# MoE experts in tiles of 256 rows, first product transposed, first weight loaded and split per tile

**Profiler page.** One profiled execution on the slowest core, in us unless ns is written; L12 is line 12 of the kernel. 1 busy time (PEld: TensorE's weight loads), 2 busy tenths in 40 slices (PEclk: granted clock), 3 DMA queues, 4 the chain that ended last, 5 costly groups with the idle time before them and its releaser, 6 DMA issues. The chain is left out here.

```text
span 1409.9 us, 28854 instructions
## 1 busy us (share of the span) xinstructions
PE 1247.9 (89%) x9370; PEld 1019.9 (72%) x9371; DVE 833.3 (59%) x2005; ACT 685.1 (49%) x1449; POOL 411.1 (29%) x530
## 2 busy tenths in 40 slices
PE   7768988899997599999999867899899999995998
PEld 3235665789897466666666557899688888885998
DVE  5548888454544667777787445569444444443666
ACT  3357766463634156666666632357433333332543
POOL 1127766331312010111110013667111111112762
PEclk9978888899999699999999977799999999998999
DMA  8134432100001443344333035667112221223654
GB/s 288 44 139 171 175 136 91 46 0 0 0 0 37 79 100 93 78 99 101 77 93 92 3 108 186 235 224 270 46 62 64 67 63 63 67 65 112 204 198 146
DMA packets 91089, 145.35 MB, mean 103 GB/s; under 512 B 12811, under 2 KB 69183, under 8 KB 88691
## 3 DMA queue, kind: packets, MB, share of 16 engines
q1 hardware_dynamic: 80387, 116.54, 27.0%
q0 software_dynamic: 9984, 27.28, 6.1%
q10 hardware_dynamic: 624, 0.32, 0.1%
HBM read 86.45 MB, written 31.59 MB: 84 GB/s over the span
## 5 line engine op out<-in xcount | busy, mean ns | idle before, releaser
L1352 DVE TENSOR_REDUCE c_mx<-c_s 128x2 f32<-128x512 f32 x256 | 164.3, 684 | 73.6 <-PE c_s L1475 73.6
L1275 ACT ACTIVATE c_probs<-c_t 128x512 f32<-128x512 f32 x256 | 138.9, 595 | 8.7 <-PE c_t L1497 5.9
L2214 POOL DMA_DIRECT2D d_z_in<-d_z_rows x69 | 37.7, 547 | 249.1 <-issue 249.1
L2241 DVE TENSOR_TENSOR de_zt_lo<-de_zt_ps,de_zt_hi 128x256 fp32r<-128x256 f32 x71 | 30.1, 424 | 103.8 <-ACT de_zt_hi L2223 103.8
L2233 ACT ACTIVATE de_gt_hi<-de_gt_ps 128x512 fp32r<-128x512 f32 x71 | 42.4, 597 | 93.7 <-PE de_gt_ps L2292 93.7
L1475 PE MATMUL c_s<-c_kt,c_qt 48*128 48x256 f32 x512 | 64.5, 331 | 26.3 <-DVE c_mx L1352 26.1
L2228 ACT ACTIVATE de_g<-de_h_ps 128x512 f32<-128x512 f32 x71 | 42.5, 599 | 90.1 <-PE de_h_ps L2286 90.1
L918 ACT ACTIVATE b_g_full<-b_hid,b_b 128x512 f32<-128x512 f32 x64 | 44.2, 691 | 86.1 <-PE b_hid L34 71.5
L693 DVE SCALAR_TENSOR_TENSOR a_c_mat<-a_qk,a_decay 128x384 f32<-128x384 f32 x128 | 65.9, 550 | 30.9 <-PE a_qk L790 25.3
L1803 POOL DMA_INDIRECT d_z_rows<-d_w_hi,dr_pos_i x64 | 68.9, 1076 | 43.2 <-DVE dr_pos_i L1952 24.8
L32 PE MATMUL de_y_ps<-d_w_hi,de_gt_hi 128*128 x284 | 80.1, 282 | 1.4 <-DVE de_gt_lo L2246 1.4
(11 more groups left out here) (365 smaller groups left out, 4147.3 us busy)
## 6 DMA issues: line engine op xcount, KB each, us to landing
a_mb<-a_maxima SPq DMA_DIRECT2D x16, 1024.0 KB, 4.8
d_z_in<-d_z_rows POOLq DMA_DIRECT2D x71, 128.0 KB, 2.3
d_y_rows<-de_ys SPq DMA_DIRECT2D x71, 128.0 KB, 1.8
c_kt<-c_k_hi SPq DMA_DIRECT2D x64, 128.0 KB, 3.2
c_qt<-c_q_hi SPq DMA_DIRECT2D x64, 128.0 KB, 3.3
d_zt_kept<-d_w_hi SPq DMA_DIRECT2D x32, 256.0 KB, 2.4
d_w_hi<-d_zt_kept SPq DMA_DIRECT2D x16, 512.0 KB, 4.6
d_w_lo<-in_w SPq DMA_DIRECT2D x16, 512.0 KB, 7.8
```

What stands on the lines that cost most here:

```text
L1275: act.activation(probs[h % PR][:], t_ps[k][:], ACT.Exp).then_inc(exp_done, 1)
L1352: dve.tensor_reduce(mx[n % 2][:, :, k, p:p + 1], s_ps[h % SB][:], AX.X, ALU.max).then_inc(max_done, 1)
```

**Starting point.**

| | us |
|---|---|
| time, median of 3 runs | 1411.2 (1406.9 to 1411.93) |
| the profiled execution's own time | 1411.45 |
| its span | 1409.9 |
| busy in the span: TensorE, VectorE, ScalarE, GpSimd | 1247.9, 833.3, 685.1, 411.1 |
| busy from 1000 to 1300 us: TensorE, VectorE, ScalarE, GpSimd | 281.73, 122.31, 104.19, 41.43 |
| granted clock of TensorE from 1000 to 1300 us, share of full speed | 0.98 |
| busy from 900 to 1000 us: TensorE, VectorE, ScalarE, GpSimd | 88.56, 72.74, 56.19, 64.76 |
| one split of an expert's weight in the routing stage: ScalarE cast, VectorE subtraction | 1.086, 1.218 |
| one load of an expert's weight (512 KB), issue to landing, median | 7.8 |

**Task.**

```python
def fake_quant_weight(w, bits=BITS):
    qmax = 2.0 ** (bits - 1) - 1
    scale = jnp.max(jnp.abs(w)) / qmax
    wq = jnp.clip(jnp.round(w / scale), -qmax - 1, qmax) * scale
    return w + jax.lax.stop_gradient(wq - w)
...
def _L1_ffn_ref(x, router_w, router_b, w1, b1, w2, b2, sw1, sb1, sw2, sb2):
    # 4096 tokens, D = 256, H = 512, E = 8 experts, 2 of them per token, S = 2 shared experts
    sh = gelu(jnp.einsum('nd,sdh->snh', xf, sw1) + sb1[:, None, :])
    shared_out = (jnp.einsum('snh,shd->nd', sh, sw2) + sb2.sum(0)) / S
    gates = xf @ router_w + router_b
    topv, topi = jax.lax.top_k(gates, TOP_K)
    probs = jax.nn.softmax(topv, axis=-1)
    comb = jnp.einsum('nke,nk->ne', jax.nn.one_hot(topi, E, dtype=xf.dtype), probs)
    h = gelu(jnp.einsum('nd,edh->enh', xf, w1) + b1[:, None, :])
    y = jnp.einsum('enh,ehd->end', h, w2) + b2[:, None, :]
    moe_out = jnp.einsum('ne,end->nd', comb, y)
    return (shared_out + moe_out).reshape(B, L, D)
```

**Patch.** The expert stage goes through 39 tiles of 256 rows. The first product is made with the hidden units on the partitions: the weight's blocks are the stationary operand and 256 rows the moving one, so the hidden tile needs no transpose; its bias is added by ScalarE's GELU, which is run twice for each 128 hidden units (full, and rounded to the high part). The first weight of a tile's expert, with its bias behind it, is loaded for that tile, cast on GpSimd and subtracted on VectorE, two tiles ahead; the first two tiles' weights are prepared at the end of routing. The second weights are still split in routing. Each region gets 256 rows of zeros behind it (18 indirect writes instead of nine). The LoRA maximum is broadcast on VectorE, turned by TensorE, and reduced on VectorE.

```diff
-        PAIR_TILES = TOP * TILES + E - 1
+        PAIR_TILES = TOP * TILES // T + E - 1
...
-    LOADED = ((1, (0, 1)), (0, (0, 1, 2, 3)), (1, (6, 7)), (0, (4, 5, 6, 7)), (1, (2, 3, 4, 5)))
-    LOAD_AT = (2, 4, 8, 9, 11)
+    LOADED = ((6, 7), (4, 5), (0, 1), (2, 3))
+    LOAD_AT = (1, 3, 5, 7)
...
-            for e in range(E + 1):
-                pool.indirect_dma_start(z_rows, bass.IndirectOffsetOnAxis(ap=pad_i[:, e:e + 1], axis=0), zeros[:],
-                                        None).then_inc(padded, 16)
+            for t in range(T):
+                for e in range(E + 1):
+                    pool.indirect_dma_start(z_rows, bass.IndirectOffsetOnAxis(ap=pad_i[:, t, e:e + 1], axis=0), zeros[:],
+                                            None).then_inc(padded, 16)
...
-    ORDER = (("turn", 0), ("first", 1), ("turn_in", 2), ("second", 0))
+    HR, AHEAD = 4, 2
+    ORDER = (("load_w", 3), ("begin", 1), ("split_w", 2), ("load", 4), ("turn_in", 2), ("first", 1), ("second", 0))
...
+            def load_w(i, u):
+                if prepared(i):
+                    return
+                after(sync, w_lo_done, i - 3)
+                e = sync.value_load(M.tiles_at[:, 0, bass.ds(i, 1)], min_val=0, max_val=E - 1)
+                sync.dma_start(w_raw[u][:], w1_in[bass.ds(e, 1)].rearrange("e p f -> p (e f)")).then_inc(w_loaded[u], 16)
...
+            def split_w(i, u):
+                if prepared(i):
+                    return
+                alone(pool, w_loaded[u], before_last(i, u), passed)
+                alone(pool, gelu_lo, KF * (i - 1), passed)
+                pool.tensor_copy(bias[u][:], w_raw[u][:, KD * FF:KD * FF + KF]).then_inc(w_hi_done, 1)
+                pool.tensor_copy(w_hi[u][:], w_raw[u][:, 0:KD * FF]).then_inc(w_hi_done, 1)
...
+            def gelu(i, u, m):
+                act.wait_ge(hid_done, KF * i + m + 1)
+                after(act, gelu_lo, KF * (i - 1) + m + 1)
+                if m == 0:
+                    after(act, y_done, i - 1)
+                act.activation(g_full[:, m, :], hid[m][:, 0:TOK], ACT.Gelu, bias=bias[u][:, m:m + 1]).then_inc(gelu_full, 1)
+                act.activation(g_hi[u][:, m, :], hid[m][:, 0:TOK], ACT.Gelu, bias=bias[u][:, m:m + 1]).then_inc(gelu_hi, 1)
...
+            def split_w(i, u):
+                if prepared(i):
+                    return
+                dve.wait_ge(w_hi_done, 2 * (i - 1))
+                dve.tensor_tensor(w_lo[u][:], w_raw[u][:, 0:KD * FF], w_hi[u][:], ALU.subtract).then_inc(w_lo_done, 1)
...
+            def hidden(i, u, m):
+                after(pe, gelu_hi, KF * (i - 1) + m + 1)
                 for c in range(KD):
+                    cols = slice(FF * c + P * m, FF * c + P * (m + 1))
+                    mm = three_passes(pe, hid[m][:, 0:TOK], (w_hi[u][:, cols], w_lo[u][:, cols]),
+                                      (zt_hi[u][:, c, :], zt_lo[u][:, c, :]), c == 0, c == KD - 1)
+                mm.then_inc(hid_done, 1)
...
-            pipeline(pe, S.PAIR_TILES, ORDER, {"turn": turn, "first": first, "turn_in": turn_in, "second": second})
+            pipeline(pe, S.PAIR_TILES, ORDER, {"begin": begin, "turn_in": turn_in, "first": first, "second": second})
```

The LoRA maximum, in `mlstm_gates`:

```diff
-            def largest(i):
-                pool.wait_ge(amax_done, i + 1)
-                pool.partition_all_reduce(amax[:, i:i + 1], amax_rows[:, i:i + 1], P, RMAX).then_inc(amax_all, 1)
...
+                dve.wait_ge(amax_done, i + 1)
+                dve.tensor_copy(amax_wide[:], amax_rows[:, i:i + 1].broadcast_to([P, P])).then_inc(amax_wide_done, 1)
...
             def scales(i):
+                dve.wait_ge(amax_turned, i + 1)
+                dve.tensor_reduce(amax[:, i:i + 1], spare_ps[:, 0:P], AX.X, ALU.max).then_inc(amax_all, 1)
...
+            def turn_amax(i):
+                pe.wait_ge(amax_wide_done, i + 1)
+                pe.wait_ge(delta_kept, 2 * PIECES)
+                after(pe, amax_all, i)
+                pe.transpose(spare_ps[:, 0:P], amax_wide[:], ident[:]).then_inc(amax_turned, 1)
...
                 if n >= 1:
                     query_part(n - 1)
+                if n in (1, 4):
+                    turn_amax(0 if n == 1 else 1)
                 turn(n)
```

More of the change, by code:

```diff
@@ L1683, in moe_route @@
         zt_in = [M.w2_hi[:, 2 + u].rearrange("p m d -> p (m d)").rearrange("p (k c t) -> p k c t", k=2, c=KD) for u in range(2)]
[L1684 removed]
+        w1_hi, w1_lo = sb("w1_hi", [P, KD, FF], F32R), sb("w1_lo", [P, KD, FF], F32R)
         rw_raw = sb("rw_raw", [P, KD, E])
@@ L1753, in _ @@
             for at in (0, S.BIAS_LO):
-                sync.dma_start(b_raw1[at:at + NE, :], b1_rows).then_inc(bias_loaded, 16)
                 sync.dma_start(b_raw2[at:at + NE, :], b2_in).then_inc(bias_loaded, 16)
             def load_expert(group):
[L1758 to L1763, removed]
+                if group == 0:
+                    sync.wait_ge(ready, 8)
+                for e in LOADED[group]:
+                    sync.dma_start(M.w2_lo[:, e].bitcast(F32), w2_in[e]).then_inc(weights_loaded[group], 16)
             def keep(r):
@@ L1786, in _ @@
                     load_expert(LOAD_AT.index(h))
+            sync.wait_ge(tables_done, 1)
+            for u in range(2):
+                e = sync.value_load(M.tiles_at[:, 0, u:u + 1], min_val=0, max_val=E - 1)
+                sync.dma_start(M.e_raw[u][:], w1_in[bass.ds(e, 1)].rearrange("e p f -> p (e f)")).then_inc(M.e_loaded[u], 16)
             for u in range(2):
@@ L1855, in hidden, with split @@
                 act.activation(g_hi[n % 2][:, m, :], hid[(n * KF + m) % HR][:, 0:TOK], ACT.Gelu, bias=b1[:, E, m:m + 1]).then_inc(gelu_hi, 1)
[L1857 to L1863, removed]
+            def split(e):
+                group = [e in experts for experts in LOADED].index(True)
+                act.wait_ge(weights_loaded[group], 32)
+                if e < 2:
                     for u in range(2):
@@ L1886, in _ @@
                     if (h, m) in SPLITS:
-                        split(*SPLITS[h, m])
-            for e in LOADED[4][1]:
-                split(4, e)
+                        split(SPLITS[h, m])
+                    if (h, m) in FIRST_TILES:
+                        split_first(FIRST_TILES[h, m])
+            split(3)
             act.wait_ge(diff_done, GROUPS)
@@ L1952, in rank @@
                 dve.tensor_copy(pos_i[:, TOP * GT * g:TOP * GT * (g + 1)], here.rearrange("p t k -> p (t k)")).then_inc(pos_done, 1)
-            chain = Chain(dve, last, 40)
+            chain = Chain(dve, last, 48)
             chain.begin(0)
@@ L2013, in probabilities, with split, split_first @@
                 chain(dve.tensor_tensor(second, first, den[:], ALU.mult))
[L2015 to L2018, removed]
+            def split(e):
+                dve.wait_ge(split_hi, ALL_SPLITS.index(e) + 1)
+                dve.tensor_tensor(M.w2_lo[:, e], M.w2_lo[:, e].bitcast(F32), M.w2_hi[:, e], ALU.subtract).then_inc(split_lo, 1)
+            def split_first(u):
+                dve.wait_ge(first_hi, 2 * (u + 1))
+                dve.tensor_tensor(M.e_lo[u][:], M.e_raw[u][:, 0:KD * FF], M.e_hi[u][:], ALU.subtract).then_inc(split_lo, 1)
             def prepare_biases():
@@ L2161, in _, with moe_experts, one @@
             output(CHUNKS - 1)
-def moe_experts(nc, S, M, ident, passed, z_rows, y_rows):
-    E, KD, KF, FF, D = S.E, S.KD, S.KF, S.FF, S.D
-    ORDER = (("turn", 0), ("first", 1), ("turn_in", 2), ("second", 0))
+def moe_experts(nc, S, M, ident, passed, w1_in, z_rows, y_rows):
+    E, KD, KF, FF, D, T, TOK = S.E, S.KD, S.KF, S.FF, S.D, S.T, S.TOK
+    HR, AHEAD = 4, 2
+    ORDER = (("load_w", 3), ("begin", 1), ("split_w", 2), ("load", 4), ("turn_in", 2), ("first", 1), ("second", 0))
     with ExitStack() as ctx:
+        def one(name, shape, dt=F32):
+            return ctx.enter_context(nc.sbuf_tensor(f"de_{name}", shape, dt))
@@ L2171, in sb, with ps @@
         def sb(name, shape, dt=F32):
-            return [ctx.enter_context(nc.sbuf_tensor(f"de_{name}{u}", shape, dt)) for u in range(2)]
-        def ps(name, shape):
-            return [ctx.enter_context(nc.psum_tensor(f"de_{name}{u}", shape, F32)) for u in range(2)]
+            return [one(f"{name}{u}", shape, dt) for u in range(2)]
+        def ps(name, shape, count):
+            return [ctx.enter_context(nc.psum_tensor(f"de_{name}{u}", shape, F32)) for u in range(count)]
         sem = cleared_semaphores(nc, ctx, "de_")
-        z = M.z_in
+        z, w_raw, w_hi, w_lo, bias = M.z_in, M.e_raw, M.e_hi, M.e_lo, M.e_bias
@@ new lines, in moe_experts @@
+        g_full = one("g_full", [P, KF, TOK])
+        g_hi, g_lo = sb("g_hi", [P, KF, TOK], F32R), sb("g_lo", [P, KF, TOK], F32R)
+        ys = sb("ys", [P, T, D])
+        hid, zt_ps, y_ps = ps("hid", [P, 512], HR), ps("zt_ps", [P, KD, TOK], 2), ps("y_ps", [P, T, D], 2)
+        z_loaded, w_loaded = [sem(f"z_loaded{u}") for u in range(2)], [sem(f"w_loaded{u}") for u in range(2)]
```

(100 more changed lines are left out.)

138 lines of the change are left out of this document (60 added, 78 removed).

**Estimate beforehand.** TensorE was taken to bound the expert stage. 1411 us less 30 there, plus 4 lost at the end of routing, less 4 in the gates stage, gave 1381 us, 8 times in 10 between 1367 and 1398.

**Outcome.** The edit saved 2.9% of the run time.

| | before | after |
|---|---|---|
| time, median of 10 runs, us | 1411.56 (1405.94 to 1417.62) | 1370.74 (1367.72 to 1374.78) |
| profiled execution, its time and its span, us | 1411.45, 1409.9 | 1367.8, 1365.9 |

The ratio of after to before is 0.971 (95% interval 0.9689 to 0.9732): 41 us less. The profiled execution of the kernel after is near the fastest of its ten, so the spans of the two traces differ by 44 us.

The account below looks back on a forecast made before the run.

Parts of the forecast that it names:

- A step of 6.1 us of work, 6.4 with the loop's overhead: Expert stage, TensorE per 256 rows: 3.2 and 0.5 us removed, 2.8 added, 3.0 and 0.3 kept; two old tiles 8.1.
- The 30 us of the expert stage: Expert stage: 71 old tiles take 283.7 us; 39 steps of 6.4 take 250, plus about 4 to fill and drain.
- The prices of single matmuls: Expert stage, TensorE: a 512-column matmul is followed after 0.22 us, a 256-column one after 0.11 to 0.12 us.
- VectorE and ScalarE stay behind TensorE: Expert stage: VectorE with its added split at about 4.6 us a step, ScalarE about 3.5, both behind TensorE.
- The feared chain over the load: Expert stage: load landing after 7.8 us, cast and subtraction set the step; 304 us, about 1431 in all; slower overall 0.07.
- Four us lost at the end of routing: End of routing: nine more GpSimd pads at 1.27 us push first input load to about 998, first transpose to about 1001.
- Four us won in the gates stage: Gates stage: VectorE's 5.83 us wait for GpSimd's rstd goes, first maximum waits for TensorE's order; 4 us saved.

**Why the prediction was right, and where a size was off.**

The prediction was 1381 us, 1367 to 1398; measured were 1370.74 us. The direction held, and so did the reason, that TensorE's work bounds the expert stage. Two sizes were off and partly cancelled: the expert stage gained 42.8 us where 30 were forecast, and the hand-over from routing to the experts cost 8.6 us where 4 were.

**The main cause.** TensorE bounds the expert stage, before and after, and its time for 256 rows became 1.80 us shorter (8.11 to 6.31 us a step). With the work that the change took away put back into the new kernel (eight transposes and four 256-column bias matmuls a step) the step was 1.39 us longer, 7.70 us, and the kernel took 1426.5 us. The rest was idle time of the old kernel: at the end of each round of its loop, two tiles, TensorE's sequencer branches back and at once reads a tile's expert number from a table, and TensorE runs out of work meanwhile. With that read, and its like in the other tile of the round, taken out of the old kernel two tiles took 0.45 us less (8.11 to 7.65 us) and the kernel 1395.9 us. Together that is 1.84 us, all of the 1.80 and 0.04 more. Against the shorter step stand the larger tiles: 39 steps of 256 rows are 3.5 more than 71 halves make, 22 us. In the traces the stage, from its first transpose to the first matmul of the combination, fell from 305.7 to 262.9 us.

**A step of 6.1 us of work, 6.4 with the loop's overhead, against 8.1 measured for two old tiles.** The step measured 6.31 us, so the size was near, but the working had not found what was saved. By the prediction's own prices the old work is 7.0 us (3.2 + 0.5 + 3.0 + 0.3) and the new 6.1, only 0.9 less; the other 0.8 came from setting a sum with 0.3 us of overhead against a measured time that held 1.1 us which the prices did not explain. Of those 1.1 us, 0.45 were the gap at the branch, some 0.4 the removed transposes and bias matmuls, which cost 1.39 and not about 1.0 us, and the rest, some 0.25, lies at least in part in the second product and the input transposes, which are dearer in both kernels (3.11 and 0.36 us in the new one, forecast 3.0 and 0.3). That the total came so near is in part luck.

**Why the new loop has no gap.** In the old kernel TensorE's sequencer takes 1.5 us from the branch to the first matmul addressed by the table read behind it, and the work ahead of that read lasts 1.1 us. Leaving out a table read ahead of the branch (1409.7 us) or moving the branch to where another read follows it (1411.9 us) changed nothing. The new loop has the branch 2.0 us ahead of the end of its step and no table read directly behind it, and no idle time of TensorE is marked there. That this order is what hides the branch in the new kernel is argued from the trace; no run put a read behind the new branch. In the trace of the old kernel the branch itself takes 215 ns in the median on TensorE's sequencer, and 45 to 56 ns on those of the other engines. The Trainium skill, Advanced Engine Details and Errata, Control Flow Timing, gives about 108 ns for a compare-and-branch; the measured times differ from it both ways.

**The 30 us of the expert stage.** They were 283.7 us less 39 x 6.4 and 4 us to fill and drain. This is the term that was mis-sized, mainly by its count: 283.7 us spans 70 of the 71 old steps, from the first input transpose to the last, so 38 of the new steps belong beside it and not 39. That is 6.4 us. A step was 0.09 us shorter than 6.4 (3.4 us in 38), and the first two steps, in which no second product runs yet, took 8.5 us where two steady ones take 12.6 (4.1 us). Behind the last transpose the new kernel takes 26.7 us against 22.0, 4.7 us more where 4 were allowed. Together these are the 13 us between 30 and 42.8.

**The prices of single matmuls** held. Columns set them: 512 columns every 0.23 us in the old kernel, 256 every 0.113 to 0.12 us in the new, so 24 small first-product matmuls cost what twelve large ones did. The Trainium skill, TensorE: Matmul & The Clock Gate, Back-to-back issue gap, has a formula for an isolated matmul from which one estimates 109 and 216 ns, close to these rows, and gives a sustained 131 ns at 512 columns, which no row here shows: the measured 0.23 us stands.

**VectorE and ScalarE stay behind TensorE.** Right: they are busy for 4.4 and 3.5 us a step, forecast 4.6 and 3.5, and with the per-tile load, cast and subtraction left out, TensorE's step stayed the same (6.22 us in the mean over the stage, with them and without) and the kernel took 1367.2 us. Work added to TensorE lengthened the step in full. The feared chain over the load (landing after 3.9 us in the median, not 7.8) did not come.

**Four us lost at the end of routing.** The price was sized too low. The prediction had GpSimd's nine more blocks of zero rows push the first input load from 987 to 998 us and the first transpose from 997.7 to about 1001; but the trace of the old kernel has 10.8 us between that load and that transpose (986.86 and 997.7), so such a load would have meant about 1009, 11 us lost. Measured from routing's last transpose to the first of the experts the loss was 8.6 us (70.9 to 79.5). With the second nine written by SyncE it was 72.0 us, and the kernel took 1361.2 us. From routing's first transpose the traces show only 4.8 us lost, near the forecast, but by luck: the transposes of routing took 3.8 us less, in a stretch that varied by 9 us between traces of the same routing code. The load was issued at 987 us as before, because GpSimd's last row write came 11 us earlier (zero rows begin at 960.15 instead of 971.25 us) and the nine more used this up.

**Four us won in the gates stage.** Right: with only the LoRA maximum changed, the old kernel took 4.2 us less. The two all-reduces of GpSimd that the change removes have records of 0.38 us each, but GpSimd shows no work for 6.5 and 6.9 us ahead of them and for 7.6 and 7.1 us behind them, and VectorE waited up to 5.83 us for what followed. What GpSimd did in that time is not shown.

**What to carry to other kernels.**

Where one engine is busy throughout a stage, count its instruction stream per unit of data by the same prices before and after; if the sum for the kernel before misses its measured time, find what is missing before the new sum is set against it. Here part of it was idle time at a loop's branch, which a new stream may hide altogether. Compare equal spans: the steps from the first to the last start on both sides. A table read directly behind a loop's branch is the place to look for such a gap; in the kernel after, work that needs no number from a table stands between them. Work moved to engines with room is free only if nothing waits for its end: here the reload in the loop was, and nine more indirect writes at the hand-over were not. Measure such a hand-over between the two events on either side of it, for the length of a whole stage varies more than what is looked for.

**What the hardware showed that was not expected.**

VectorE's subtraction of two SBUF operands was held up by GpSimd's cast. Timeline after, GpSimd and VectorE:
```profile
1107.43 1.03 POOL L2244 CAST d_e_hi<-d_e_raw 128x1024 fp32r<-128x1024 f32 x1
...
1107.71 1.03 DVE L2294 TENSOR_TENSOR de_g_lo<-de_g_full,de_g_hi 128x256 fp32r<-128x256 f32 x1 [0.57 <-ACT de_g_hi L2268]
```
A subtraction of this shape takes 0.42 us in the median (417 ns) and up to 1.25 us from 1010 to 1220 us; with the load, cast and subtraction of the weight left out the longest took 0.43 us. Here it starts during the cast and ends 0.3 us after it. The Trainium skill, SBUF — State Buffer, Who interferes with whom, says that a VectorE instruction with two SBUF inputs contends with a GpSimd instruction that reads SBUF; the trace agrees. It cost nothing here: with that work left out TensorE's step stayed the same.
